# A four-layer graph network: the last layer's edges carried through the node passes, and its projection moved to the last pass

**Profiler page.** How to read it: one execution, slowest core, us unless ns; L and a number is a source line. 1 busy time by engine, 2 the same in 40 slices (tenths; PEclk the granted TensorE clock), 3 DMA queues, 4 the chain that set the end, 5 groups by cost and what they waited for, 6 DMA issues and landing times. The chain is left out here.

```text
span 6038.8 us, 87213 instructions
## 1 busy us (share of the span) xinstructions
PE 3924.4 (65%) x26226; PEld 3213.3 (53%) x26226; DVE 4855.0 (80%) x12074; ACT 3209.0 (53%) x7853; POOL 4020.1 (67%) x2756
## 2 busy tenths in 40 slices
PE   7699851077776777745555699788879600455555
PEld 1198740067776777735555699677768500122222
DVE  8798684099996999978898699899967400899999
ACT  0032100099998777756777422699943311455556
POOL 6677778768887788868888654433345588555554
PEclk9899975599999999977666799899999855677777
DMA  7899777799999999989999899799931144544443
GB/s 277 275 389 348 262 217 176 176 360 382 381 381 307 301 312 314 313 281 342 357 364 350 302 418 418 271 348 345 346 128 41 29 35 35 181 176 176 178 178 138
DMA packets 596564, 1601.48 MB, mean 265 GB/s; under 512 B 98068, under 2 KB 250641, under 8 KB 596109
## 3 DMA queue, kind: packets, MB, share of 16 engines
q1 hardware_dynamic: 312346, 1094.87, 49.8%
q0 software_dynamic: 185024, 141.65, 15.2%
q10 hardware_dynamic: 98738, 359.53, 14.8%
HBM read 848.77 MB, written 746.95 MB: 264 GB/s over the span
## 5 line engine op out<-in xcount | busy, mean ns | idle before, releaser
L1382 PE MATMUL ps<-ident,big 128*128 128x128 f32 x6076 | 819.7, 282 | 488.1 <-ACT big L717 240.2
L1382 PEld LDWEIGHTS ps<-ident,big 128*128 128x128 f32 x6076 | 709.4, 146 | 528.2 <-issue 453.9
L1601 PE MATMUL ps<-big,ident 128*128 128x512 f32 x784 | 466.1, 750 | 780.1 <-POOL big L611 393.2
L1390 PE MATMUL ps<-weight,big 128*128 128x128 f32 x7448 | 953.7, 282 | 16.8 <-ACT big L712 6.7
L1390 PEld LDWEIGHTS ps<-weight,big 128*128 128x128 f32 x7448 | 900.9, 197 | 53.8 <-issue 50.3
L647 ACT ACTIVATE big<-ps 128x1024 f32<-128x1024 f32 (+2 forms) x490 | 488.9, 998 | 533.2 <-PE ps L1382 328.9
L531 POOL DMA_INDIRECT edge_sums<-scatter_rows,scatter_index x392 | 659.0, 1681 | 161.9 <-issue 115.3
L1601 PEld LDWEIGHTS ps<-big,ident 128*128 128x128 f32 x784 | 181.9, 244 | 1063.7 <-issue 1063.7
L1408 PE MATMUL ps<-ident,edges_key 128*128 128x128 f32 x1176 | 279.0, 325 | 537.1 <-DVE same_target L1056 439.4
L1056 DVE TENSOR_TENSOR same_target<-ps,own_and_carried_key 128x1024 f32<-128x1024 f32 x392 | 479.0, 1222 | 156.7 <-PE ps L1408 150.2
L516 POOL DMA_INDIRECT big<-layer_sums,edges_index x392 | 435.3, 1111 | 162.3 <-issue 107.9
(11 more groups left out here) (189 smaller groups left out, 11264.4 us busy)
## 6 DMA issues: line engine op xcount, KB each, us to landing
state<-big SPq DMA_DIRECT2D x196, 640.0 KB, 7.7
big<-state SPq DMA_DIRECT2D x196, 512.0 KB, 13.3
big<-edge_sums SPq DMA_DIRECT2D x196, 512.0 KB, 7.4
big<-in_x_dram SPq DMA_DIRECT2D x194, 512.0 KB, 12.1
projected_1a<-big SPq DMA_DIRECT2D x98, 640.0 KB, 14.6
big<-projected_1a SPq DMA_DIRECT2D x98, 640.0 KB
projected_1b<-big SPq DMA_DIRECT2D x98, 640.0 KB, 10.2
big<-projected_1b SPq DMA_DIRECT2D x98, 640.0 KB
```

What stands on the lines that cost most here:

```text
L1382: last = nc.tensor.transpose(out[:, g - cols[0], :], a[:, g * D:(g + 1) * D], ident[:, :])
L1390: last = nc.tensor.matmul(out[:, g, :], a[:, g * D:(g + 1) * D], weight[:, :], start=True, stop=True)
L1601: last = nc.tensor.matmul(ps[:, 2 * (q % U) + h, :], ident[:, :], a, start=k == 0, stop=k == 1)
```

**Old kernel.**

| | before |
|---|---|
| median of 3 runs | 6048.1 us (6039.14 to 6053.96) |
| profiled execution | 6040.9 us, span 6038.8 us |
| PE / DVE / ACT / POOL busy | 65% / 80% / 53% / 67% |
| mean granted TensorE clock | 0.844 of full speed |
| p4 | about 3,400 to 3,815 us |
| p5 | about 3,815 to 4,440 us |
| e4, gather and products | about 4,440 to 4,780 us |
| e4, scatters | about 4,780 to 5,152 us |
| p6 | about 5,152 to 6,039 us |

**Reference program.**

```python
def _L2_gnn_ref(feat, W, b, gamma, beta, src, dst):
    h = feat * jax.lax.rsqrt(deg_out)[:, None]
    h = h @ W
    agg = jax.ops.segment_sum(h[s], d, num_segments=N)      # edges and self-loops
    h = agg * jax.lax.rsqrt(deg_in)[:, None] + b
    mean = jnp.mean(h, axis=0)
    var = jnp.mean(jnp.square(h - mean), axis=0)
    hn = (h - mean) * jax.lax.rsqrt(var + BN_EPS) * gamma + beta
    return jnp.where(hn > 0, hn, LEAKY_SLOPE * hn)

def _L3_gnn_ref(x, edge_index, edge_type, relation_weights, lin_w, lin_b, ln_gamma, ln_beta):
    xs = x[src]
    for r in range(relation_weights.shape[0]):
        mask = (edge_type == r)[:, None]
        msg = msg + jnp.where(mask, xs @ relation_weights[r], jnp.zeros((), x.dtype))
    agg = jax.ops.segment_sum(msg, dst, num_segments=N)
    out = agg / deg[:, None]
    h = x @ lin_w.T + lin_b + out
    mu = jnp.mean(h, axis=-1, keepdims=True)
    var = jnp.mean((h - mu) ** 2, axis=-1, keepdims=True)
    return ln_gamma * (h - mu) * jax.lax.rsqrt(var + LN_EPS) + ln_beta

x = _layernorm(x + _L2_gnn_ref(x, ...), axis=-1)
x = _layernorm(x + _L3_gnn_ref(x, ...), axis=-1)
```

**Patch.** p4 handles ten columns: it also gathers the source rows of the third layer's sums, scales them (ScalarE), and transposes and stores all ten columns, in transposed form. The new pass w5 loads them, applies the batch norm in place on ScalarE and the leaky branch on VectorE as one operation, max(0.01 h, h), where p5 had two ScalarE operations and a GpSimd subtraction. It adds the residual, normalises all ten columns, and takes the two edge columns on to relation products, sums over equal targets and scatter-adds into Z in the same pass. e4 is gone. Z is no longer written by p5: it is zeroed earlier, half in the first layer's edge sums and half in its scatters. The node projection moves to p6, where TensorE adds it to Z / degree in PSUM; the first layer norm's centring is folded into the weights beforehand, so that its variance is a sum of squares. In p6 GpSimd multiplies by 1/degree, by gamma and adds the biased residual; the residual sum goes from TensorE to VectorE, and VectorE normalises five of eight nodes of the output instead of three.

```diff
+            def w5_moves(t, s, live):
+                if live(t):
+                    wait(sp, w5["h_back"], t - UE + 1)
+                    sp.dma_start(ht[:, s, :], VT[t]).then_inc(state_in[s], 16)
+                if live(t - 2):
+                    b, q = t - 2, (s - 2) % UE
+                    freed(sp, state_stored, 3, b, q, slots=UE)
+                    wait(sp, gatT_ps, b - UE + 1)
+                    sp.dma_start(xt5[:, q, :], X2[b]).then_inc(slot_in[q], 16)
+                if live(t - 7):
+                    b, q = t - 7, (s - 7) % UE
+                    wait(sp, w5["x_out"], b + 1)
+                    sp.dma_start(Xb[b], xt5[:, q, 0:ED]).then_inc(state_stored[q], 16)
+            steps(sp, NB, 7, w5_moves, UE)
+            after_w5(sp)
...
+                    q = s % U
+                    wait(sp, p6["ua"], t - UL + 1)
+                    sp.dma_start(xin6[:, s, :], Xb[t]).then_inc(slot_in[s], 16)
+                    wait(sp, p6["proj"], t - U + 1)
+                    sp.dma_start(zin6[:, q, :], Zb[t]).then_inc(zin_in[q], 16)
...
-                wait(pool, p4["za"], t + 1)
-                freed(pool, z_stored, p4["zs"], t, s % U)
-                wait(pool, p4["v_T"], t - U + 1)
-                nc.gpsimd.tensor_tensor(g3(vb[:, s % U, :]), g3(ab[:, s, :]), per_node(cD, t),
-                                        ALU.mult).then_inc(p4["v"].sem, 1)
-            steps(pool, NB, 0, p4_body, UE)
+                if live(t):
+                    wait(pool, p4["vs_T"], t - UE + 1)
+                    rows_in("p4", A3[:, :], eidx[:, SRC, :], lambda k: ab[:, s, (G + k) * D:(G + k + 1) * D], t, s)
+                if live(t - 3):
+                    b, q = t - 3, (s - 3) % UE
+                    wait(pool, p4["za"], b + 1)
+                    nc.gpsimd.tensor_tensor(g3(ab[:, q, 0:ED]), g3(ab[:, q, 0:ED]), per_node(cD, b),
+                                            ALU.mult).then_inc(p4["v"].sem, 1)
+            each(NB, 3, p4_body)
             after_p4(pool)
...
-                wait(pool, p5["hT"], t + 1)
-                nc.gpsimd.tensor_tensor(hl[:, s, :], hl[:, s, :], vv[:, s, :], ALU.subtract).then_inc(p5["leaky"].sem, 1)
-            steps(pool, NB, 0, p5_body)
-            after_p5(pool)
-
-            def gather4(t, s, live):
-                wait(pool, gatT_ps, t - UE + 1)
-                rows_in("e4", X[:, :], eidx[:, SRC, :], lambda k: gat[:, s, k * D:(k + 1) * D], t, s)
-            each(NG, 0, gather4)
-            all_groups(pool, gathered, GATHERS["e4"])
-            each(NG, 0, lambda t, s, live: rows_out("e4", Z[:, :], DST, sca_row, t, s))
-            after_edges(pool, "e4")
+            def w5_body(t, s, live):
+                b = t - DEPTH["w5"]
+                if live(b):
+                    rows_out("w5", Z[:, :], DST, sca_row, b, (s - DEPTH["w5"]) % UE)
+            each(NB, DEPTH["w5"], w5_body)
+            after_w5(pool)
...
             def p6_body(t, s, live):
+                if live(t - 1):
+                    b, q = t - 1, (s - 1) % U
+                    pool.wait_ge(zin_in[q], nth(3, b, q))
+                    nc.gpsimd.tensor_tensor(g3(zin6[:, q, :]), g3(zin6[:, q, :]), per_node(rd3, b),
+                                            ALU.mult).then_inc(p6["gz"].sem, 1)
+                if live(t - 5):
+                    b, q = t - 5, (s - 5) % UL
+                    wait(pool, p6["y"], b + 1)
+                    nc.gpsimd.tensor_tensor(g3(y6[:, q, :]), g3(y6[:, q, :]), per_feature(g4B),
+                                            ALU.mult).then_inc(p6["gam"].sem, 1)
                 if live(t - 4):
                     b, q = t - 4, (s - 4) % UL
...
+                    wait(pool, p6["x_T"], b + 1)
                     nc.gpsimd.tensor_tensor(g3(xin6[:, q, :]), g3(xin6[:, q, :]), per_feature(e4B),
                                             ALU.add).then_inc(p6["xb"].sem, 1)
...
                     zero_batch(A2b, t)
+                    if t % 2 == 0:
+                        zero_batch(Zb, t)
...
                 zero_batch(A3b, t)
+                if t % 2 == 1:
+                    zero_batch(Zb, t)
...
+                    b, q = t - 3, (s - 3) % UE
+                    wait(act, p4["za"], b + 1)
+                    for c in range(G, C):
+                        last = nc.scalar.activation(ab[:, q, c * D:(c + 1) * D], ab[:, q, c * D:(c + 1) * D], ACT.Copy,
+                                                    scale=cD[:, b * C + c:b * C + c + 1])
+                    last.then_inc(p4["vs"].sem, 1)
+                if live(t - 5):
+                    b, q = t - 5, (s - 5) % U
+                    wait(act, p4["v_T"], b + 1)
+                    nc.scalar.activation(vT[:, q, 0:ED], pair_flat(3), ACT.Copy).then_inc(p4["vT_in"].sem, 1)
+            steps(act, NB, 5, p4_body, UE)
...
+                    act.wait_ge(state_in[s], nth(3, t, s, slots=UE))
+                    last = nc.scalar.activation(ht[:, s, :], ht[:, s, :], ACT.Identity, bias=bnB[:, 0:1], scale=bnA[:, 0:1])
+                    last.then_inc(w5["hT"].sem, 1)
...
+                    nc.scalar.activation(sq6[:, q, :], pair_flat(1 + b % 3), ACT.Square).then_inc(p6["sq"].sem, 1)
...
+                        last = nc.scalar.activation(y6[:, q, g * D:(g + 1) * D], pair(1 + i % 3)[:, g, :], ACT.Copy,
+                                                    scale=both["rs"][:, r, g:g + 1])
...
+                    nc.vector.tensor_tensor(xt5[:, m, :], wide(0), xt5[:, m, :], ALU.add).then_inc(w5["ua"].sem, 1)
+                if live(t - 1):
+                    a = ht[:, (s - 1) % UE, :]
+                    wait(dve, w5["hT"], t - 1 + 1)
+                    nc.vector.scalar_tensor_tensor(out=a, in0=a, scalar=0.01, in1=a, op0=ALU.mult,
+                                                   op1=ALU.max).then_inc(w5["leaky"].sem, 1)
...
+                        last = nc.vector.scalar_tensor_tensor(
+                            out=a, in0=ps[:, 4 + k, i * D:(i + 1) * D], scalar=typm[:, i, d * K + k:d * K + k + 1], in1=a,
+                            op0=ALU.mult, op1=ALU.add)
+                    last.then_inc(rel_chain, 1)
...
+                    for g in range(C):
+                        last = nc.vector.bn_stats(wn["six"][:, q, g, :], xt5[:, m, g * D:(g + 1) * D])
+                    last.then_inc(w5["chain3"].sem, 1)
...
+                    same_targets("w5", t - 9, s - 9)
...
+                    nc.vector.tensor_tensor(y6[:, m, :], y6[:, m, :], xin6[:, m, :], ALU.add).then_inc(p6["ua"].sem, 1)
...
+                    nc.vector.tensor_reduce(both["var"][:, q, 0:G], g3(sq6[:, (s - 3) % 2, :]), AXX,
+                                            ALU.add).then_inc(p6["ssq"].sem, 1)
...
+                        last = nc.vector.bn_stats(six[:, g, :], y6[:, m, g * D:(g + 1) * D])
+                    last.then_inc(p6["stats"].sem, 1)
...
+                        last = nc.vector.tensor_scalar(xo6[:, o, g * D:(g + 1) * D], y6[:, m, g * D:(g + 1) * D],
...
+                    wait(pe, w5["leaky"], b + 1)
+                    wait(pe, w5["ua"], b)
+                    transpose_cols(g3(wide(0)), ht[:, q, :], range(C), w5["h_back"])
...
+                    wait(pe, rel_chain, (t - 10 + 1) * (R - 1))
+                    sums("w5", t - 10, s - 10, relmsg[:, (s - 10) % M, :], None)
...
+                    transpose_cols(pair(0), xin6[:, s, :], range(G), p6["x_T"])
+                if live(t - 2):
+                    b, q = t - 2, (s - 2) % U
+                    out = 2 * (1 + b % 3)
+                    wait(pe, p6["xT_in"], b + 1)
+                    wait(pe, p6["gz"], b + 1)
+                    wait(pe, p6["y"], b - 3 + 1)
                     for g in range(G):
                         if g % 4 == 0:
+                            nc.tensor.matmul(ps[:, out + g // 4, :], ones[:, :],
                                              bl_rows[:, :].unsqueeze(1).to_broadcast([P, 4, D]), start=True, stop=False)
+                            nc.tensor.matmul(ps[:, out + g // 4, :], ident[:, :], zin6[:, q, g * D:(g + 4) * D],
+                                             start=False, stop=False)
+                        last = nc.tensor.matmul(pair(1 + b % 3)[:, g, :], xT6[:, (s - 2) % 2, g * D:(g + 1) * D], Wls[:, :],
                                                 start=False, stop=g % 4 == 3)
```

More of the change, by code:

```diff
@@ L73, in batches @@
             return a[0:n * B, :].rearrange("(b p g) f -> b p (g f)", p=P, g=G)
-        Xb, Zb, Vb, Z0b, A1b, A2b, A3b = (batches(a, NB) for a in (X, Z, V, Z0, A1, A2, A3))
+        Xb, Zb, Z0b, A1b, A2b, A3b = (batches(a, NB) for a in (X, Z, Z0, A1, A2, A3))
         x_full, out_full = batches(x, NB - 1), batches(out, NB - 1)
@@ L612, in p6_body @@
                                             ALU.add).then_inc(p6["xb"].sem, 1)
-            steps(pool, NB, 4, p6_body, UL)
+            each(NB, 5, p6_body)
         @block.scalar
@@ L790, in _, with w5_body @@
             after_p4(act)
```

(179 more changed lines are left out.)

420 lines of the change are left out of this document (136 added, 284 removed).

**Predicted.** VectorE was taken to bound the new leaky pass; last pass: VectorE's work plus GpSimd waits. Statistics, leaky and last passes, 560 + 885 + 955 = 2,400 us against 2,640, less 20, gain about 220 us: 5,830 us, range 5,720 to 5,960.

**After the run.** The edit saved 0.93% of the run time.

The changed kernel took 6,012.5 us as a median of 20 runs (5,966 to 6,049), the kernel before 6,057.5 us in 20 runs beside it (6,039 to 6,125). The ratio is 0.9907, with a 95% interval of 0.9879 to 0.9934. The runs of the changed kernel fall in two groups, ten from 5,966 to 5,996 us and ten from 6,029 to 6,049 us, with none between. So no run took the median: the groups' own medians, 5,977 and 6,039 us, are 80 and 19 us under that of before. The profiled run (6,038.0 us, span 6,036.3) is of the upper group, and its span is only 2.5 us under that of before. The passes differ by far more than that.

The account below looks back on a forecast made before the run.

Parts of the forecast that it names:

- the last pass: Final pass, p6: 9.5 us a batch, 955 us, from VectorE's own 6.9 us plus some 2.6 us of waits.
- the stretch ahead of the changed passes: Everything before p4: 20 us given back to zeroing Z earlier.
- the leaky pass: New pass w5: bound by VectorE at 8.5 us a batch, 98 batches and 50 us of filling, 885 us.
- the statistics pass: BN statistics pass p4 with ten columns, gathers and GpSimd issuing two gathers: 5.5 us a batch, 560 us.
- 2,640 us: Before the change: statistics pass, leaky/residual pass, third edge exchange and last pass together take about 2,640 us.
- the waits of VectorE on GpSimd in the last pass: Last pass: VectorE's two-operand SBUF work stands still while GpSimd computes, some 2.6 us a batch.
- the forecast's own rival: Last pass: none of GpSimd's 6.6 us overlaps VectorE, 13.5 us a batch, kernel near 6,220 us; chance of slower 0.09.
- The edge exchange as a stage of its own: Third edge exchange, about 710 us with 372 us of unoverlapped scatters: removed as a stage, its work moved into the leaky pass.

**Why the prediction was wrong.**

The gain was forecast at about 220 us and measured at 45 us between the medians. The main cause is the last pass: it was put at 955 us and took 1,186 us in the profiled run, a batch at 12.0 us instead of 9.5, because VectorE stands still for most of the 6.6 us that GpSimd computes in each batch. Of the other terms, the stretch ahead of the changed passes came out 70 us longer than forecast, the leaky pass 93 us and the statistics pass 21 us shorter. And the time of these passes before was summed to 2,640 us where the trace of before has 2,608, which takes 32 us more off the gain.

- **The step that failed: the waits of VectorE on GpSimd in the last pass, put at 2.6 us a batch.** The mechanism was named rightly, that some of VectorE's SBUF work stands still while GpSimd computes, but the term was mis-sized: the waits are about 5 us. With GpSimd's three operations cut to one node of eight and every wait kept, the batch took 7.1 us instead of 12.0, which is 4.9 us less, the pass 756 us and the kernel 5,598 us. The operations themselves say the same: five a batch at 1,398 ns, where one takes 0.33 us with GpSimd idle, are 5.3 us. For the batch, the forecast's own rival, that none of GpSimd's 6.6 us is hidden and a batch takes 13.5 us, was nearer than its 9.5.
- **The 2.6 us had no row behind it, and the trace of before had more.** In the last pass of the kernel before, with only two GpSimd operations (4.7 us a batch), three small two-operand operations took 1,711, 1,130 and 1,040 ns, where one of the same size that was not held took 197 ns. That is some 3.3 us of waits a batch already. Two of the three, by line:

```profile
L1322 DVE TENSOR_TENSOR mean<-bn_six 128x16 f32<-128x16 f32 x104 | 117.5, 1130 | 0.2 <-issue 0.2
...
L1344 DVE SCALAR_TENSOR_TENSOR var<-diff,var 128x16 f32<-128x16 f32 x104 | 108.2, 1040 | 0.3
```

- **What had been left out of that term, first.** The forecast let only two-operand SBUF work stand still, so the five normalising operations counted as free to run. In the kernel before they read PSUM in the last pass and took 400 ns. The change adds the residual on VectorE and leaves the sum in SBUF, and with the source in SBUF they took 1,398 ns; put back on a PSUM source, with all of GpSimd's work in place, they took 401 ns. That alone brought the pass down by 73 us only, to 1,113 us, because the two-operand operations next in line then waited (up to 2,257 ns for eight values). The trace of before had shown the wait in p5, its pass of batch norm, leaky branch and layer norm, where the same operation reads SBUF. In these instructions in order of time, of the kernel before, four of them take 1.70 us, the first begun while GpSimd computes: it lasts 0.93 us, until GpSimd's operation is over. Two with GpSimd idle take 0.59 us together:

```profile
4100.38 2.36 POOL L592 TENSOR_TENSOR same_target<-same_target,big 128x1024 f32<-128x1024 f32 x1 [3.56 <-ACT big L801]
...
4101.89 1.70 DVE L1216 TENSOR_SCALAR big<-big,mean,rs 128x128 f32<-128x128 f32 x4
...
4103.76 0.59 DVE L1216 TENSOR_SCALAR big<-big,mean,rs 128x128 f32<-128x128 f32 x2
```

- **And second.** The forecast let most of GpSimd's 6.6 us run beside VectorE's other work. In this loop it cannot: the last operation of VectorE's batch releases ScalarE's root, ScalarE's scaling releases GpSimd, and GpSimd starts when VectorE's reduction and statistics, which lost nothing beside it, are done. Released from ScalarE's result, with its work unchanged, GpSimd ran partly beside them, and the batch fell to 10.2 us. With VectorE normalising three nodes instead of five the batch still took 11.6 us: fewer operations to hold do not shorten GpSimd. With the third GpSimd operation nearly removed, 1.5 us less of GpSimd's work gave 1.5 us less of the batch.
- **The leaky pass with the edges in it** was forecast at 885 us, bound by VectorE. The bound was right (VectorE busy 694 of 700 us), the time 93 us too long: the pass took 792 us. A batch took 7.75 us (2,169 VectorE instructions in that stretch at 24 a batch), not 8.5, as the forecast added means of operations that overlap at their ends; 98 such batches leave some 32 us for filling and emptying the pipeline, not 50. The leaky operation and the statistics had their forecast prices:

```profile
L1257 DVE BATCH_NORM_STATS2 bn_six<-big 128x6 f32<-128x128 f32 x980 | 197.7, 277 | 0.0
...
L1244 DVE SCALAR_TENSOR_TENSOR big<-big 128x1280 f32<-128x1280 f32 x98 | 145.2, 1482 | 1.6 <-ACT big L831 1.6
```

  These are groups by line of the new leaky pass of the changed kernel. The edge exchange as a stage of its own is gone, as forecast, and with it the 372 us of scatters that nothing overlapped.
- **The statistics pass** took 539 us where 560 was forecast, but not for the reason that was summed. The sum reckoned with DMA and GpSimd; VectorE had no idle time at all (440 of 440 us busy), with a DMA share of 0.99, and no run parts the two. The hold-up that the sum left out is in it. The groups by line of that pass:

```profile
L1200 DVE TENSOR_TENSOR big<-big 128x1280 f32<-128x1280 f32 x98 | 274.7, 2803 | 0.1
...
L582 POOL TENSOR_TENSOR big<-big,rsqrt_deg 128x1024 f32<-128x1024 f32 x98 | 187.2, 1910 | 13.8 <-DVE big L1200 12.1
```

  The sum of ten columns takes 2,803 ns, where a sum of the same shape took 1,481 ns in the pass before it, in which GpSimd has DMAs to issue and no arithmetic. Both read two operands from SBUF, and the DMA share was no lower in that pass (1.04).
- **The stretch ahead of these passes** became 90 us longer in the profiled run, where 20 us were allowed for zeroing Z. Some 11 us fall before w2, where Z is zeroed, and 17 in w4. The pass w3, an earlier pass whose code is unchanged, took 56 to 62 us longer in four of the six traces of changed kernels (762 to 768 us from the table that VectorE makes ahead of it to the first VectorE operation of w4) and about as long as before (706 us) in the two others (707 and 709 us). That fits the two groups of run times of the changed kernel, some 60 us apart, but no run ties the two together. What selects the longer form was not tried and stays open.

The Trainium skill, page "SBUF — State Buffer", section "SBUF: two separate sides", says that VectorE and GpSimd share one pair of SBUF ports as an exclusive lock for a whole instruction, and that VectorE takes part in it with an operation that has two SBUF inputs or runs in a two-port mode. The trace agrees: three normalising operations with an SBUF source took 2.38, 2.39 and 1.93 us beside GpSimd operations of 2.35, 2.35 and 1.90 us. The page "VectorE: DVE Perf Modes", section "Mode 2×_2P — use both read ports for one tensor", keeps that mode to SBUF sources. That agrees with 1,398 ns from SBUF and 401 ns from PSUM.

**What to carry to other kernels.**

Before an operation's source is moved from PSUM to SBUF, look at what GpSimd computes at that time: the operation may become one that GpSimd holds up, and its price then is GpSimd's, not its own. Price GpSimd's arithmetic by when it starts in the loop: if it is released by the chain that has just let VectorE through its free work, most of it is open (here about 5 of 6.6 us a batch), and what helped here was starting it earlier or shrinking it. A group that has become cheap in a profile has not shown that its wait is gone; look for who waits now.

**What else the runs showed.**

The reduction of 1,024 values (1,213 ns) and the statistics (278 ns) read one operand from SBUF and were not held up: the few reductions that began while GpSimd computed, as at 4,877.3 us of the changed kernel, took 1.22 us, and eight statistics operations took 1.64 us beside GpSimd as they did alone. So one source in SBUF is not enough to be held; of the single-source operations here it was the normalising one.

In w3, whose code is unchanged, the longer form shows in the rows of busy time by stretch of the changed kernel, and of the kernel that normalises from PSUM, where w3 had its shorter form:

```profile
2000.00:2560.00 560.00, 428.79 (x3482) 416.01 (x3480) 514.33 (x379) 388.57 (x1063) 468.05 (x296) 0.95 0.96 284
```

```profile
2000.00:2560.00 560.00, 444.10 (x3829) 428.36 (x3828) 560.00 (x416) 427.16 (x1166) 457.47 (x328) 1.00 1.04 311
```

VectorE is busy 514 of 560 us in the one and all of 560 us in the other, with 379 and 416 instructions, and DMA moves 284 and 311 GB/s.
